# Graph network, second layer: edges taken in the order of targets, messages scattered to their place by source, summed in a second pass

**Profile.** One profiled execution on the slowest core, in us unless ns is written; L12 is line 12 of the kernel. 1 busy time (PEld: TensorE's weight loads), 2 busy tenths in 40 slices (PEclk: granted clock), 3 DMA queues, 4 the chain that ended last, 5 costly groups with the idle time before them and its releaser, 6 DMA issues. The chain is left out here.

```text
span 4842.7 us, 62793 instructions
## 1 busy us (share of the span) xinstructions
PE 2676.5 (55%) x11096; PEld 1931.2 (40%) x11097; DVE 2518.7 (52%) x6342; ACT 995.8 (21%) x2693; POOL 2577.1 (53%) x2880
## 2 busy tenths in 40 slices
PE   1000002554536666665999994248888854566655
PEld 0000001444422556653666662135555533455533
DVE  7900003333333777775666664856666664555533
ACT  0000000444420000002343431025445520000011
POOL 0577770777731766743666660045555513777700
PEclk9999997556655666666777775668888876555555
DMA  7521006555532666651112210076666612444510
GB/s 153 18 22 19 14 14 64 173 179 175 176 89 80 185 186 183 191 133 44 52 54 53 53 50 7 0 229 212 209 203 215 207 44 65 130 130 131 126 16 13
DMA packets 478149, 520.21 MB, mean 107 GB/s; under 512 B 223315, under 2 KB 330342, under 8 KB 477830
## 3 DMA queue, kind: packets, MB, share of 16 engines
q1 hardware_dynamic: 342437, 263.17, 19.8%
q0 software_dynamic: 105696, 255.49, 19.6%
q10 hardware_dynamic: 29952, 0.87, 0.3%
HBM read 411.49 MB, written 107.77 MB: 107 GB/s over the span
## 5 line engine op out<-in xcount | busy, mean ns | idle before, releaser
L931 POOL DMA_INDIRECT l3e_gat<-t_z,l3e_idx x416 | 409.3, 984 | 296.8 <-PE l3e_ps_o L1010 174.6
L1010 PE MATMUL l3e_ps_o<-l3e_gat,l3e_hot 128*128 128x258 f32 x1664 | 509.2, 454 | 87.9 <-DVE l3e_gat L2048 73.1
L711 POOL DMA_INDIRECT l2e_gat<-t_h,l2e_idx x416 | 413.4, 994 | 218.3 <-issue 108.9
L931 POOL DMA_INDIRECT l1e_gat<-t_kv,l1e_idx x416 | 405.9, 976 | 178.6 <-issue 115.7
L227 POOL DMA_INDIRECT rec_s<-scat_s_out,scat_s_idx x390 | 401.4, 1029 | 133.6 <-issue 109.8
L931 POOL DMA_INDIRECT l3f_gat<-t_zo,l3f_idx x416 | 403.7, 971 | 123.7 <-issue 106.4
L711 POOL DMA_INDIRECT l0e_gat<-t_hr,l0e_idx x416 | 409.2, 984 | 111.9 <-issue 95.7
L1010 PEld LDWEIGHTS l3e_ps_o<-l3e_gat,l3e_hot 128*128 128x128 f32 x1664 | 350.9, 225 | 214.1 <-ACT l3e_gat L2054 100.4
L1123 DVE TENSOR_TENSOR l_acc<-l_acc,l3e_ps_o 128x516 f32 x416 | 287.2, 690 | 192.4 <-PE l3e_ps_o L1010 184.0
L2054 ACT ACTIVATE l3e_gat<-l3e_gat 128x128 f32<-128x128 f32 x1248 | 367.0, 389 | 0.0
L807 PE MATMUL l0e_ps_o<-l0e_gat,l0e_hot 128*128 128x128 f32 x832 | 193.7, 406 | 279.8 <-ACT l0e_gat L826 279.8
(11 more groups left out here) (492 smaller groups left out, 5588.6 us busy)
## 6 DMA issues: line engine op xcount, KB each, us to landing
t_hot<-l0e_hot SPq DMA_DIRECT2D x104, 256.0 KB, 2.7
t_hot_t<-l0e_hot_t SPq DMA_DIRECT2D x104, 256.0 KB, 2.1
l1e_hot_t<-t_hot_t SPq DMA_DIRECT2D x104, 256.0 KB, 3.4
l1e_hot<-t_hot SPq DMA_DIRECT2D x104, 256.0 KB, 3.6
l3e_hot<-t_hot SPq DMA_DIRECT2D x104, 256.0 KB, 3.9
l3f_hot<-t_hot SPq DMA_DIRECT2D x104, 256.0 KB, 2.8
t_hot_tb<-l0e_hot_tb SPq DMA_DIRECT2D x104, 128.0 KB, 2.5
l3e_hot_t<-t_hot_tb SPq DMA_DIRECT2D x104, 128.0 KB, 5.0
```

The source lines that it names most:

```text
L711: pool.indirect_dma_start(out=gat[:, q, u, :], out_offset=None, in_=table, in_offset=bass.IndirectOffsetOnAxis(ap=idx[:, q, u:u + 1], axis ...
L931: pool.indirect_dma_start(out=gat[:, p, u, :], out_offset=None, in_=table, in_offset=bass.IndirectOffsetOnAxis(ap=idx[:, p, u:u + 1], axis ...
L1010: ins = pe.matmul(ps_o[:, b + k, 0:banks_w], lhsT=lhs, rhs=gat[:, m.r, u, k * banks_w:(k + 1) * banks_w], start=True, stop=True)
```

**Starting point.**

| what | value |
|---|---|
| median of 3 runs | 4841.37 us (4840.65 to 4844.55) |
| profiled execution, its own time / its span | 4844.48 us / 4842.7 us |
| busy share of the span: PE, PEld, DVE, ACT, POOL | 55%, 40%, 52%, 21%, 53% |
| granted TensorE clock, mean | 0.717 |
| DMA | 520.21 MB, 107 GB/s over the span |
| rank by source | from about 33 to 165 us |
| layout, tile fetch, scatter of records | about 165 to 738 us |
| first layer's edge loop | about 847 to 1,403 us |
| L2's edge loop | about 2,247 to 2,910 us |

**Reference program.**

```python
h = x @ W_in
W_ij = ssp(f_ij[:, 0, :] @ Wf1 + bf1) @ Wf2 + bf2      # f_ij: 32 features of an edge
W_ij = W_ij * f_ij_cutoff
x_ij = h[idx_j] * W_ij                                   # idx_j = dst
out = jax.ops.segment_sum(x_ij, idx_i, num_segments=N)   # idx_i = src
return ssp(out @ Wo1 + bo1) @ Wo2 + bo2
```

**Patch.** The order by source is no longer built in the setup. The ranking and the scatter of records by source are gone; a copy of the edge features, transposed on the host to 32 x edges, is put into a DRAM table with the first loads. The rank of each edge by its source's block (now in the order of targets) is computed inside the first layer's loop, one bucket per loop step, in pieces between the sums; that loop also clears the table of messages with one transfer per step. L2 becomes two passes. The first (`messages`) walks the tiles by target: it loads feature columns and the stored transposed one-hot matrices, spreads the rows of `h` (now held in on-chip memory) to the edges by a matmul, multiplies with the filters, and GpSimd scatters each message with its source's place in the block (132 numbers) to DRAM. The second (`collect`) reads the messages in linear order, eight tiles at a time, makes one-hot matrices of the sources and sums the products of all 416 tiles in seven PSUM banks, which are opened and closed by matmuls of zeros.

The core of the diff:

```diff
-    rec_s = dram("rec_s", (P * T, FR))
+    t_msg = dram("t_msg", (2 * P * T, MW))
+    t_ft = dram("t_ft", (EF, TR * P + P))
...
                         sp.dma_start(e_src[:], a["src"]).then_inc(loaded, 16)
+                        sp.dma_start(t_ft, a["ft"]).then_inc(features_in, 16)
...
-                        sp.dma_start(recs[:, :, 0:32], a["f"]).then_inc(f_loaded, 16)
-                        rank_vector(dve, c, rs, key_s, place_s, True)
-                        place_to_row(dve, c.link, rs, place_s, row_s, True)
-                        rank_tensor(pe, rs)
-                        scatter_pool(pool, ss, row_s, recs, rec_s)
-                    sp.dma_start(rs4[:], rec_s.rearrange("(p t) f -> p t f", p=P)[:, :, 32:36]).then_inc(r_loaded, 16)
...
+                            sp.dma_start(t_msg[0:P * T, :].rearrange("(p t) f -> p (t f)", p=P)
+                                         [:, bass.ds(i * CH * MW, CH * MW)], blank[:]).then_inc(blanked, 16)
...
+                        def bucket(b):
+                            link(dve.tensor_scalar(hit[:], key[:], iota_f[:, bass.ds(b, 1)], None, ALU.is_equal))
+                            dve.sem_inc(hit_ready, 1)
+                        def rank_step(b, q):
+                            if q == 0:
+                                dve.wait_ge(counted, b + 1)
+                                link(dve.tensor_tensor_scan(run[:], ps_tot[:, 0:T], zero[:], base[:, 0:1], ALU.add, ALU.add))
+                                link(dve.scalar_tensor_tensor(sblk[:], tau_e[:], base[:, 0:1], sblk[:], ALU.is_ge, ALU.add))
+                            elif q == 1:
+                                link(dve.tensor_tensor(spot[:], run[:], ps_pre[:, 0:T], ALU.add))
+                                link(dve.tensor_tensor(spot[:], spot[:], hit[:], ALU.mult))
+                            elif q == 2:
+                                bucket(b + 1)
+                                link(dve.tensor_tensor(place[:], place[:], spot[:], ALU.add))
+                            else:
+                                link(dve.tensor_scalar(base_i[:], run[:, T - 1:T], float(P - 1), None, ALU.add))
+                                link(dve.tensor_scalar(base_i[:], base_i[:], -P, None, ALU.bitwise_and))
+                                link(dve.tensor_copy(base[:], base_i[:]))
 
...
+                                if not (isinstance(i, int) and i == STEPS - 1):
+                                    rank_step(i, q)
...
+                            if not (isinstance(i, int) and i == STEPS - 1):
+                                pe.wait_ge(hit_ready, i + 1)
+                                pe.matmul(ps_pre[:, 0:T], lhsT=tri_m1[:], rhs=hit[:], start=True, stop=True)
+                                pe.matmul(ps_tot[:, 0:T], lhsT=ones_bf[:], rhs=hit[:], start=True, stop=True)\
+                                    .then_inc(counted, 1)
...
+            def messages(name):
...
+                                    for u in range(G):
+                                        pool.indirect_dma_start(
+                                            out=t_msg, out_offset=bass.IndirectOffsetOnAxis(ap=idx[:, q, u:u + 1], axis=0),
+                                            in_=msg[:, q, u, :], in_offset=None).then_inc(sent[q], 16)
...
+                            def front(i, q):
+                                n, b, r = i * 4 + q, q % 2, q % 4
+                                pe.wait_ge(ft_in[r], (i + (q // 4 + 1)) * (16 * G))
+                                wait(pe, s["y_read"], n - 1)
+                                pe.matmul(ps_h[:, b, :], lhsT=wf1[:], rhs=ft[:, r, :], start=True, stop=True)\
+                                    .then_inc(s["hid"], 1)
+                            def back(i, q):
+                                n, b = i * 4 + q, q % 2
+                                pe.wait_ge(s["soft"], n + 1)
+                                wait(pe, made, n * 2 - 2)
+                                for u in range(G):
+                                    pe.matmul(ps_w[:, b, u, :], lhsT=ones_bf[0:3, :], rhs=bias3[:, 0, :],
+                                              start=True, stop=False)
+                                    ins = pe.matmul(ps_w[:, b, u, :], lhsT=s["sp"][:, b, u * P:(u + 1) * P], rhs=wf2[:],
+                                                    start=False, stop=True)
+                                ins.then_inc(s["sp_used"], 1)
+                            def spread_rows(i, q):
+                                n, b, r = i * 4 + q, q % 2, q % 4
+                                ks = block_numbers(pe, mybir.EngineType.PE, blk_i, i * 16 + q * G)
+                                pe.wait_ge(hot_t_in[r], (i + (q // 4 + 1)) * 16)
+                                wait(pe, cut_, n - 1)
+                                for u in range(G):
+                                    ins = pe.matmul(ps_n[:, b, u, :], lhsT=hot_t[:, r, u, :],
+                                                    rhs=h_all[:, bass.ds(ks[u] * D, D)], start=True, stop=True)
+                                ins.then_inc(spread, 1)
+                            def body(i):
+                                for q in range(4):
+                                    if exists(i, q + 2):
+                                        front(i, q + 2)
+                                    if exists(i, q + 1):
+                                        back(i, q + 1)
+                                        spread_rows(i, q + 1)
...
+                                for u in range(G):
+                                    ins = act.activation(near[:, b, u, :], ps_n[:, b, u, :], ACT.Copy,
+                                                         scale=cutoff[:, b, u:u + 1])
+                                ins.then_inc(cut_, 1)
...
+                                    dve.tensor_tensor(msg[:, q, :, 0:D], near[:, b, :, :], ps_w[:, b, :, :], ALU.mult)\
+                                        .then_inc(made, 1)
...
+            def collect(name):
...
+                            def load(i, r):
+                                wait(sp, summed, i * 4 + (r - 3))
+                                sp.dma_start(rows[:, r, :, :].rearrange("p g f -> p (g f)"),
+                                             view[:, bass.ds((i * 4 + r) * (GC * MW), GC * MW)]).then_inc(rows_in[r], 16)
...
+                            def one_hots(i, r):
+                                dve.wait_ge(rows_in[r], (i + 1) * 16)
+                                wait(dve, summed, i * 4 + (r - 1))
+                                dve.tensor_tensor(hot[:, r % 2, :, :], iota_f[:].unsqueeze(1).to_broadcast([P, GC, P]),
+                                                  rows[:, r, :, D:D + 1].to_broadcast([P, GC, P]),
+                                                  ALU.is_equal).then_inc(hot_ready, 1)
...
+                            for b in range(7):
+                                ins = pe.matmul(ps[:, b, :], lhsT=blank[:, 0:P], rhs=blank[:], start=True, stop=False)
...
+                            def tiles(i, r):
+                                ks = block_numbers(pe, mybir.EngineType.PE, sblk_i, (i * 4 + r) * GC) + \
+                                    block_numbers(pe, mybir.EngineType.PE, sblk_i, (i * 4 + r) * GC + G)
+                                pe.wait_ge(hot_ready, i * 4 + (r + 1))
+                                for u in range(GC):
+                                    ins = pe.matmul(sums[:, bass.ds(ks[u] * D, D)], lhsT=hot[:, r % 2, u, :],
+                                                    rhs=rows[:, r, u, 0:D], start=False, stop=False)
+                                ins.then_inc(summed, 1)
...
+                            for b in range(7):
+                                ins = pe.matmul(ps[:, b, :], lhsT=blank[:, 0:P], rhs=blank[:], start=False, stop=True)
...
-            edge_sums("l2e", t_h, D, dst2_i, rs4[:, :, 2], sblk_i, rs4[:, :, 0:1], 1, D, acc, 1, rows, filters)
+            messages("l2m")
+            collect("l2c")
```

More of the change, by code:

```diff
@@ L28 @@
 RW = 144
-FR = 36
+MW = D + 4
+EF = 32
 BIG = 1.0e30
@@ L163, in rank_vector @@
             bucket(0)
-            with c.loop(0, NB, 8 if align else 6) as b:
+            with c.loop(0, NB, 6) as b:
                 dve.wait_ge(s["counted"], b + 1)
@@ L193, in place_to_row @@
             link(dve.tensor_copy(s["spot"][:], s["pl_i"][:]))
[L194 to L202, removed]
+            link(dve.scalar_tensor_tensor(s["run"][:], s["run"][:], float(TR), s["spot"][:],
                                      ALU.mult, ALU.add))
@@ L369, in _ @@
                         link(dve.tensor_copy(recd[:, :, 6], e_tmp[:]))
+                        link(dve.tensor_copy(recd[:, :, 7], edge_i[:]))
                         dve.wait_ge(viol_sum, 1)
@@ L389, in gnn_program @@
                 placed, passed, reloaded = sem("pass_placed"), sem("pass_scattered"), sem("pass_reloaded")
+                f_idx = SB(s2, "f_idx", [P, 1], I32)
```

(94 more changed lines are left out.)

291 lines of the change are left out of this document (177 added, 114 removed).

**Outcome.** Slower: a run takes 0.73% more time than it did.

| what | before | after |
|---|---|---|
| median | 4841.01 us (4834.43 to 4844.55, 4 runs) | 4879.4 us (4869.92 to 4881.67, 4 runs) |
| ratio, 95% interval | | 1.0073 [1.0055, 1.0091] |
| profiled execution, its span | 4842.7 us | 4876.0 us |
| mean granted TensorE clock | 0.717 | 0.664 |
| first layer's loop, first gather | 847.4 us | 417.6 us |

The kernel became slower by 0.7%. The setup gave 430 us (847.4 - 417.6), of which 426 were still in hand when L2's edge work began (2246.5 - 1820.8). That work then took 1,137 us (1820.8 to 2958.0) where it had taken 680 (2246.5 to 2926.1), and 458 us went back.

A forecast was written before the change was run, and what follows sets the result against it. It took GpSimd's scatter by source to bound the setup and TensorE the second layer. Terms -420 + 30 - 15 + 40 + 153 - 7 gave -219, near 4,625 us; it said 4,635, range 4,530 to 4,750.

The forecast's parts named there:

- setup without ranking and scatter by source, with feature copy and lighter reload: Setup: without ranking and scatter the stage ends near 316 us, not 738 (-420); feature copy +30, reload -15.
- ranking inside the first layer's loop: First layer's loop: VectorE has room for the ranking, but some of its operations will block GpSimd, +40 us.
- node table not stored, and what else lies before L2's edge work: Before the second layer's edge work: the store of the node table goes, -7 us.
- message pass: Second layer, first pass: transposes go, filter matmuls stay, spreading replaces summing; GpSimd about 550 us, with TensorE's register loads 600.
- second pass: Second layer: 416 sums at 0.37 to 0.47 us each, plus clearing and a barrier, about 215 us.
- TensorE the bound: Second layer: TensorE sets its time, 662 us before the change; the layer goes to 815, +153.
- register loads: Message pass: TensorE's register loads come on top of GpSimd's about 550 us, giving 600.
- slow side: Second layer: scatters and spreading serialise near 8 us a quarter (830 us), second pass 300 us; about 4,940 us, slower 0.05.

**Why the prediction was wrong.**

The forecast was 4,635 us, 219 us faster by its sum; measured were 4,879 us, 38 slower. Its terms, one by one:

| term | forecast | measured | from |
|---|---|---|---|
| setup without ranking and scatter by source, with feature copy and lighter reload | -405 | -430 | first gather 847.4 to 417.6 us |
| ranking inside the first layer's loop | +40 | +12 | next loop's lead over before, 429.8 to 417.3 us |
| node table not stored, and what else lies before L2's edge work | -7 | -8 | lead 417.3 to 425.7 us |
| message pass | 600 | 866 | 1820.8 to about 2,686 us |
| second pass | 215 | 253 | 2695.4 to about 2,948 us |

**The setup was read rightly.** The scatter by source bounded it while the tile fetch had long ended; with it gone the fetch's last transfer is issued at 329.1 us instead of the scatter's end after 726.

**The ranking cost less than forecast.** I feared that VectorE's operations would block GpSimd, as in the setup before, where a scatter during a long VectorE operation took 4,344 ns instead of 958. In the loop a gather takes 993 ns on average where it took 984; the ranking's operations over all tiles last 0.5 to 1.1 us, those of the setup up to 3.7. The Trainium skill ("SBUF — State Buffer", section "SBUF: two separate sides") says that VectorE and GpSimd share a port pair that one of them holds for a whole instruction. The trace of the kernel before agrees for such a scatter: it began 0.1 us after the start of a VectorE operation of 3.65 us and ended 0.8 us behind its end. Why the ranking's shorter operations cost the gathers so little, no run shows.

**The step that failed is the message pass at 600 us**: the forecast called TensorE the bound, took its durations from the loop before, and with them that loop's granted clock of 0.76, and only added register loads. It put nothing for a lower clock or for a wait of TensorE. The main cause of the result is that TensorE runs nearly all of the message pass at the lower of its two clock levels, 1.2 GHz: the granted clock there is 0.53, a pair of filter passes takes 0.80 us instead of 0.49, and a quarter of four tiles 8.26 us instead of the 5.8 that 600 us need. With the order of work and the ring of waits untouched, 24 small matmuls a quarter, added where TensorE waited, brought the clock to 1.00, the quarter to 5.99 us and the kernel to 4,679 us, 200 us less than the change. That is one run, but the difference is 4%, and repeated runs of one kernel lay within 0.7% here.

**What part the new wait has.** The pass has a serial ring in each quarter: spreading (TensorE), cutoff (ScalarE), product and then the next softplus sum (VectorE), filters (TensorE). The sum waits in it only because it was written behind the product. The prediction saw no such ring. Its slow side spoke of scatters and spreading in series, near 8 us a quarter and 4,940 us in all, with a chance of 0.05; the trace shows nothing of it on GpSimd's side, where the scatters waited for VectorE 337 us. That its 8 us lie near the measured 8.26 is luck. At an unchanged low clock the ring itself is worth little: with TensorE's spreading put before the filters, the ring no longer held TensorE, the clock stayed at 0.50, and 52 us were won (4,827 us). With the sum moved ahead of the wait, nothing else changed, the kernel took 4,590 us, 0.949 of the kernel before [0.946, 0.953] and 290 us less than the change. TensorE's clock was then low for 24 us, with quarters of 7.4 us, and high for the next 24, with quarters of 4.1 to 4.9 us, in turns. So the forecast's 600 us were within reach of the design (the scatters then span 562 us, where the change took 846), and one operation's place in VectorE's program kept them away. About 94 of these 284 us would have come at the low clock (0.9 us in each of 104 quarters, an estimate from the quarter's 8.26 and 7.36 us); the rest came with the clock.

**What the clock followed** is settled only in part. With the ring untouched, the clock went with TensorE's wait for the softplus sum at the high level. In the change the clock rose now and then, TensorE was done sooner and waited 1.57 us instead of 0.73, and the clock fell within the quarter. With eight small matmuls in the gap TensorE was listed busy for 99%, yet in a quarter in which the clock rose it still waited 1.10 us, and the clock fell again (mean 0.52; 4,902 us). With 24 the wait left was 0.23 us, and the clock stayed at 1.00. Where the ring was cut, this no longer explains it. TensorE was listed busy for all of the time in both orders with the sum early: with filters, then spreading, the clock was high for half of the time, and with spreading first it never rose in the 600 us looked at (4,829 us). So the profile's busy share does not tell the clock. In the second order the weight loads of the spreading came 1.50 us late in each quarter; whether that kept the clock low no run tested, and the cause stays open. The Trainium skill ("TensorE: Matmul & The Clock Gate", section "Part 1: The HAM clock gate (the "warmup" mystery)") says that the throttled clock is the default, and that activity releases it. The trace agrees for the added work (0.53 in the change, 1.00 with 24 matmuls more); it does not show, by that sentence, why an order that is listed busy throughout stayed at 0.50.

**The second pass was mis-sized by 38 us**, and for a reason that the forecast's sum had put only on the message pass, and its slow side alone on the second: TensorE's loads of block numbers. Eight tiles take 4.4 us (230 us for 52 groups), of which TensorE computes 2.1 to 3.3. With the sums sent to fixed places, so that no numbers are read (which leaves out the block that each sum belongs to), the stretch from its first load to the next stage fell from 263 to 137 us. In the message pass, where TensorE has filters queued in front of the spreading, such loads leave no gap ahead of it in the timeline; no run took them out there.

**What to carry to other kernels.**

Before costing a new loop from the rows of an old one, write down which operation of each engine waits for which, in program order, and look for a ring through the slowest engine: an operation that needs nothing from a wait should be issued ahead of it (worth 290 us here, and nothing once TensorE spread first). TensorE's durations hold only at the clock at which they were read; a loop with more waits can run them at half the rate, so forecast both levels (here 4.1 and 7.4 us a quarter) and give each a chance. When a gap is to be filled, measure it at the high clock, where it is longer (1.57 and not 0.73 us here). Register loads for addresses that change with each matmul showed as gaps where nothing was queued in front of them (the second pass), and as none behind queued filters (the first).

**What the runs showed of the hardware.**

- Doing more on TensorE made the loop faster: 24 small bf16 matmuls a quarter (1.5 us) took 2.3 us off a quarter of 8.26 us, by the clock alone.
- TensorE at 100% listed busy held 0.50 in one order of its matmuls, and in another was at 1.2 and 2.4 GHz in turns of 24 us.
- Of two amounts of work put into a gap, only the one that also filled it at the high clock raised the clock: eight matmuls left a wait of 1.10 us there and a mean clock of 0.52, 24 left 0.23 us and 1.00.
- An indirect scatter of 128 rows of 528 bytes costs GpSimd 0.97 us and 0.30 us to the next, as a gather does (0.95 and 0.30); the rows landed a median 2.3 us after their issue.
- Eight register loads a group, with eight changing addresses in PSUM, cost about 2.4 us a group (126 us over 52 groups), part of it by the clock, which rose from 0.79 to 0.98 without them.
